# MLP bias as a weight row, norm affine in the copy, padded gate bias, maximum by reduction, rotation as two sums, and a new order of stages

## The diff under test

- The b2 bias becomes a row of the second MLP weight (row 341). The matching hidden row is 1: a zero column of w1, an offset of 1 and a gelu row set to 1 by GpSimd. The 16 separate bias matmuls go.
- The MLP norm's gain and offset are applied by ScalarE as it copies the transposed input. The scaling of w1 and the 24 matmuls that folded the offset into b1 go.
- The gate bias matmul reads 128 rows (3 with values, the others zero) where it read 3.
- The lower bound of the sums of squares is taken by a reduction over pairs (sum, 1e-24), where a tensor_scalar did it.
- The rotation on GpSimd is two additions of half the width, where it was one with a reversed axis.
- The inputs of all four sequences are loaded first, then the mLSTM weights in four pieces, all by SyncE's queue.
- SLOTS and BANKS are new: every engine's order of stages differs.

The new tables are cut to a few lines here.

```diff
+HIDP = HID + 1
+KB = [128, 128, HIDP - 256]
...
-BIAS_ROWS = 96
+BIAS_ROWS = 128
...
     "setup": {
         "picks": (None, None, None, (  0,), None),
-        "split_biases": (None, None, (  9,), None, (  0,)),
-        "masks": (None, None, None, (  2,), None),
-        "scale_weights": (None, (  6,), None, (  7,), None),
-        "fold_biases": (( 16,), None, ( 15,), None, None),
-        "scale_tables": (None, None, None, (  8,), None),
+        "split_biases": (None, None, ( 10,), None, (  0,)),
+        "masks": (None, None, None, (  5,), None),
+        "fold_biases": (( 13,), None, ( 12,), None, None),
+        "scale_weights": (None, None, None, (  6,), None),
+        "scale_tables": (None, None, None, (  7,), None),
...
-        "heads_q": (( 11,   2,  56,  37), (  8,   4,  30,  19), None, None, None),
...
+        "heads_k": (( 10,   2,  47,  33), None, ( 11,   8,  37,  26), None, None),
...
+        "heads_q": (( 11,   5,  66,   8), (  7,   4,  38,   5), None, None, None),
...
-        "mlp_down": ((236, 216, 237, 238), None, (225, 204, 228, 231), None, None),
...
+        "mlp_down": ((228, 231, 238, 237), None, (215, 222, 231, 229), None, None),
...
-    "0123456710452360457123452367104523104567123045671320567341025761012570612354706154263704623462150762",
...
+    "0123456701243567043567043657064537061425370641253706412536720415367204367210567021437045621506407634",
...
-        ones_bf = sb("ones_bf", [SPLIT, P], BF16)
+        ones_bf = sb("ones_bf", [P, P], BF16)
...
-        w1_sb = sb("w1_sb", [C, DEPTH, 2 * HID])
+        w1_sb = sb("w1_sb", [C, DEPTH, 2, HIDP])
         w2_sb = sb("w2_sb", [P, DEPTH, 3, C])
-        b1_c = sb("b1_c", [P, 2 * DEPTH, 3])
+        b1_c = cols[:, B1:B1 + 6 * DEPTH].rearrange("p (w k) -> p w k", k=3)
         rot = sb("rot", [P, DEPTH, NT, 2, 2, D])
 
-        NB = HD + DEPTH * C
+        NB = HD
         bias_n = sb("bias_n", [BIAS_ROWS, NB // BIAS_ROWS])
         bias_rest = sb("bias_rest", [BIAS_ROWS, NB // BIAS_ROWS])
         bias_parts = sb("bias_parts", [BIAS_ROWS, SPLIT, NB // BIAS_ROWS], BF16)
-        bias3 = sb("bias3", [SPLIT, NB], BF16)
+        bias3 = sb("bias3", [P, NB], BF16)
...
-        ss = per_seq("ss", [P, NT, 2, H])
+        ss = per_seq("ss", [P, NT, 2 * H, 2])
...
-        w1_raw = lent[:, 0:DEPTH * 2 * HID].rearrange("p (l n) -> p l n", l=DEPTH)
-        at = DEPTH * 2 * HID
-        w_out_raw = lent[:, at:at + 4 * C].rearrange("p (k c) -> p k c", k=4)
-        at += 4 * C
+        w_out_raw = lent[:, 0:4 * C].rearrange("p (k c) -> p k c", k=4)
+        at = 4 * C
...
-        qk_loaded = sem("mlstm_qk_weights_loaded")
-        vo_loaded = sem("mlstm_vo_weights_loaded")
+        mw_loaded = [sem(f"mlstm_{name}_weights_loaded") for name in "qkvo"]
...
                 def mlp_up(b, l, k):
                     a, m = HB[k]
                     wait_evacuated(made[b, l, "nT"])
-                    once.wait(w1_ready, 1)
+                    once.wait(layer_loaded, 16 * 4)
                     use = claim((b, l, f"up{k}"))
-                    T.matmul(use.tile[0:m, 0:SEQ], w1_sb[:, l - 1, HID + a:HID + a + m], nT[b][:, :], start=True, stop=True)
-                    full(use, to_act, T.matmul(use.tile[0:m, SEQ:2 * SEQ], w1_sb[:, l - 1, a:a + m], nT[b][:, :],
-                                                    start=True, stop=True))
+                    T.matmul(use.tile[0:m, 0:SEQ], w1_sb[:, l - 1, 1, a:a + m], nT[b][:, :], start=True, stop=True)
+                    full(use, to_act, T.matmul(use.tile[0:KB[k], SEQ:2 * SEQ], w1_sb[:, l - 1, 0, a:a + KB[k]], nT[b][:, :],
+                                               start=True, stop=True))
...
                 def mlp_down(b, l):
                     use = claim((b, l, "down"))
                     for k in range(len(HB)):
                         wait_evacuated(made[b, l, f"up{k}"])
-                    bias = bias3[:, HD + (l - 1) * C:HD + l * C]
                     for t in range(NT):
                         o = use.tile[:, t * C:(t + 1) * C]
-                        for k, (a, m) in enumerate(HB):
-                            T.matmul(o, hid[b][0:m, k, t * P:(t + 1) * P], w2_sb[0:m, l - 1, k, :], start=(k == 0), stop=False)
-                        last = T.matmul(o, ones_bf[:, :], bias, start=False, stop=True)
+                        for k, m in enumerate(KB):
+                            last = T.matmul(o, hid[b][0:m, k, t * P:(t + 1) * P], w2_sb[0:m, l - 1, k, :],
+                                            start=(k == 0), stop=(k == 2))
                     full(use, to_dve, last)
...
-                    full(o, to_dve, last)
-                    o = claim("b1")
-                    for l1 in range(DEPTH):
-                        for w in range(2):
-                            for k, (a, m) in enumerate(HB):
-                                c = (l1 * 2 + w) * 3 + k
-                                last = T.matmul(o.tile[0:m, c:c + 1], w1_raw[:, l1, w * HID + a:w * HID + a + m],
-                                                cols[:, LB + l1:LB + l1 + 1], start=True, stop=True)
                     full(o, to_dve, last)
...
-                load_x(0)
-                sp.dma_start(mw[:, 0:2, :], mlstm_w[:, 0:2, :]).then_inc(qk_loaded, 16)
-                load_x(1)
+                for b in range(SEQS):
+                    load_x(b)
+                for j in range(4):
+                    sp.dma_start(mw[:, j, :], mlstm_w[:, j, :]).then_inc(mw_loaded[j], 16)
                 sp.dma_start(bias_n[:, :], bias_rows).then_inc(bias_loaded, 16)
-                load_x(2)
-                load_x(3)
                 sp.dma_start(w_out_raw, w_out_in).then_inc(raw_loaded, 16)
-                sp.dma_start(w1_raw, w1).then_inc(raw_loaded, 16)
                 sp.dma_start(lent[:, tables_at:raw_end], rotary).then_inc(raw_loaded, 16)
                 sp.dma_start(wqkv_sb[:, :, :], wqkv).then_inc(layer_loaded, 16)
                 sp.dma_start(wo_sb[:, :, :, :], wo).then_inc(layer_loaded, 16)
+                sp.dma_start(w1_sb[:, :, :], w1).then_inc(layer_loaded, 16)
                 sp.dma_start(w2_sb[:, :, :, :], w2).then_inc(layer_loaded, 16)
 
                 def place_biases(b, l):
                     sp.wait_ge(parts_ready, 1)
+                    sp.wait_ge(rows_zeroed, 1)
...
+                    g.memset(bias3[:, :], 0.0).then_inc(rows_zeroed, 1)
...
+                    g.memset(gel[b][:, 2, :], 1.0)
...
                     p = prod[place(products, b, l, "query", t, 2)[0]]
-                    straight_half = p[:, 0, :, :, :].rearrange("p w h (u d) -> p (w h) u d", u=2)
-                    crossed_half = p[:, 1, :, :, :].rearrange("p w h (u d) -> p (w h) u d", u=2)[:, :, ::-1, :]
-                    g.tensor_tensor(rotr[j][:, :, :, :].rearrange("p w h (u d) -> p (w h) u d", u=2), straight_half,
-                                    crossed_half, ALU.add).then_inc(prod_read.sem, 1)
-                    prod_read.next()
+                    for half in range(2):
+                        a, o = half * 32, 32 - half * 32
+                        ins = g.tensor_tensor(rotr[j][:, :, :, a:a + 32].rearrange("p w h d -> p (w h) d"),
+                                              p[:, 0, :, :, a:a + 32].rearrange("p w h d -> p (w h) d"),
+                                              p[:, 1, :, :, o:o + 32].rearrange("p w h d -> p (w h) d"), ALU.add)
+                        ins.then_inc(prod_read.sem, 1)
+                        prod_read.next()
 
                 def inverse_norms(b, l, t):
                     pool.wait_ge(ss_ready[b].sem, ss_ready[b].next())
-                    g.tensor_tensor(rs[b][:, t, :, :], ss[b][:, t, :, :], minus_half[:, :].unsqueeze(1).broadcast_to([P, 2, H]),
+                    g.tensor_tensor(rs[b][:, t, :, :], rs[b][:, t, :, :], minus_half[:, :].unsqueeze(1).broadcast_to([P, 2, H]),
                                     ALU.pow).then_inc(norms_ready[b].sem, 1)
 
                 def scale_rotated(b, l, t):
...
                     use = made[b, l, "nT"][0]
-                    A.activation(nT[b][:, :], wait_full(use)[:, 0:SEQ], ACT.Copy).then_inc(use.free, 1)
+                    if l == MLSTM:
+                        A.activation(nT[b][:, :], wait_full(use)[:, 0:SEQ], ACT.Copy).then_inc(use.free, 1)
+                        return
+                    once.wait(gates_loaded, 16)
+                    A.activation(nT[b][:, :], wait_full(use)[:, 0:SEQ], ACT.Identity, scale=cols[:, LG + l - 1:LG + l],
+                                 bias=cols[:, LB + l - 1:LB + l]).then_inc(use.free, 1)
...
-                def scale_w1(b, l):
-                    once.wait(raw_loaded, 16 * 3)
-                    once.wait(gates_loaded, 16)
-                    for l1 in range(DEPTH):
-                        ins = A.activation(w1_sb[:, l1, :], w1_raw[:, l1, :], ACT.Copy, scale=cols[:, LG + l1:LG + l1 + 1])
-                    ins.then_inc(w1_ready, 1)
-
```

(126 more changed lines are left out.)

13 lines of the change are left out of this document (removed), and 118 rows, old and new, of the table SLOTS.

## The computation

```python
# block 1: mLSTM, 8 heads of 64
o_g = sigmoid(x @ Wo.T + bo)          # bo is the gate bias
h = h / maximum(abs(sum(n * q)), 1) * o_g
out = layernorm(h) * ln_g + ln_b ; out = out @ W_out.T

# block 2: two layers of
def l2norm(t): return t / clip(norm(t), 1e-12)
q, k, v = split(shift_token(x) @ wqkv)
q, k = rotary_xpos(l2norm(q) * qs, l2norm(k) * ks)   # q*cos*scale + rotate_half(q)*sin*scale
x = x + local_attention(q, k, v) @ wo                # window 64
h = layernorm(shift_token(x)) * lg + lb
a, g = split(h @ w1 + b1)                            # 341 each
x = x + (a * gelu(g)) @ w2 + b2
```

## Baseline

| what | us |
|---|---|
| median of 3 runs (lowest, highest) | 283.36 (283.15, 283.86) |
| the profiled execution's own time | 282.48 |
| its span, slowest of 8 cores | 280.5 |
| span of the other cores | 278.0 to 279.4 |
| TensorE matmul busy | 254.3 (91%) |
| GpSimd busy | 193.1 (69%) |
| VectorE busy | 191.0 (68%) |
| ScalarE busy | 176.1 (63%) |

### One profiled run, no edit

The page is one execution under the profiler, slowest core; times in us unless marked ns, Lnnn a source line. Parts: engine busy times, 40 slices in busy tenths (PEclk is TensorE's granted clock), DMA queues, the critical chain, the costliest instruction groups (busy, mean ns, idle before and its releaser), DMA issues.

```text
span 280.5 us, 6365 instructions; the slowest of 8 cores (278.0 to 280.5 us)
## 1 busy us (share of the span) xinstructions
PE 254.3 (91%) x2482; PEld 184.9 (66%) x2482; DVE 191.0 (68%) x398; ACT 176.1 (63%) x523; POOL 193.1 (69%) x167
## 2 busy tenths in 40 slices
PE   0199999999999999997999999999999999799892
PEld 0077664886565587764687668586767768589681
DVE  1336316767899788879995888586989693352376
ACT  1028816447572665485878896789887899674330
POOL 5312531255479996989999999968999999841212
PEclk9999979999999999999999999999999999799996
DMA  6991000000000002001001100201000020200001
GB/s 171 278 308 36 4 0 1 6 0 6 14 1 2 0 4 58 12 20 21 0 2 30 28 1 16 64 0 28 12 9 2 13 56 22 49 0 13 9 21 56
DMA packets 10366, 9.65 MB, mean 34 GB/s; under 512 B 6112, under 2 KB 8288, under 8 KB 10208
## 3 DMA queue, kind: packets, MB, share of 16 engines
q1 hardware_dynamic: 10048, 8.57, 11.6%
q10 hardware_dynamic: 288, 0.67, 1.0%
HBM read 5.56 MB, written 0.52 MB: 22 GB/s over the span
## 4 chain that ended last, share of the span: by engine, by line
PE 63%; POOL 19%; DVE 7%; issue 4%; DMA 4%; SPq 1%; ACT 1%; POOLq 0%; DVEq 0%
PE bank L599 9%; POOL rs L912 6%; PE bank L506 6%; PE bank L494 6%; PE bank L589 5%; POOL rotr L906 5%; PE bank L676 4%; PE bank L641 3%; POOL rotr L921 3%; POOL work L927 3%; DMA x_in<-x 3%; PE bank L561 3%; PE bank L535 3%; PE bank L631 3%; PE bank L653 2%
## 5 line engine op out<-in xcount | busy, mean ns | idle before, releaser
L1043 ACT ACTIVATE work<-bank,nbias 128x128 f32<-128x128 f32 x128 | 45.4, 381 | 7.4 <-DVE nbias L1268 7.4
L599 PE MATMUL bank<-wqkv_sb,nT 128*128 128x512 f32 x96 | 47.7, 609 | 0.7 <-ACT work L1043 0.7
L912 POOL TENSOR_TENSOR rs<-ss,minus_half 128x16 f32<-128x16 f32 x16 | 46.5, 2907 | 0.4
L906 POOL TENSOR_TENSOR rotr<-prod 128x1024 f32<-128x1024 f32 x16 | 37.8, 2362 | 7.0 <-DVE prod L1255 7.0
L1255 DVE TENSOR_TENSOR prod<-bank,rot 128x1024 f32<-128x1024 f32 x32 | 38.4, 1212 | 4.5 <-ACT sqr L1026 4.3
L927 POOL TENSOR_TENSOR work<-work,rden 128x1024 f32<-128x1024 f32 x16 | 30.3, 1896 | 7.0 <-DVE rden L1280 7.0
L921 POOL TENSOR_TENSOR rotr<-rotr,rs 128x1024 f32<-128x1024 f32 x16 | 30.4, 1901 | 1.0
L1043 ACT ACTIVATION_READ_ACCUMULATOR work<-bank,nbias 128x1 f32 x128 | 28.3, 221 | 0.0
L871 POOL TENSOR_SCALAR veps<-stats 128x2 f32<-128x2 f32 x24 | 4.7, 195 | 32.0 <-DVE stats L1127 32.0
L1026 ACT ACTIVATE sqr<-bank 128x512 f32<-128x512 f32 x32 | 19.5, 610 | 10.4 <-PE bank L599 10.3
L887 POOL TENSOR_SCALAR_AFFINE_SELECT work<-work 128x512 f32<-128x512 f32 x16 | 9.7, 637 | 22.6 <-ACT work L1007 22.6
(11 more groups left out here) (139 smaller groups left out, 610.1 us busy)
## 6 DMA issues: line engine op xcount, KB each, us to landing
work<-v SPq DMA_DIRECT2D x16, 128.0 KB, 2.4
wqkv_sb<-wqkv_in SPq DMA_DIRECT2D x1, 1536.0 KB, 10.5
stream<-stream SPq DMA_DIRECT2D x16, 56.0 KB, 2.0
work<-w_in SPq DMA_DIRECT2D x1, 682.0 KB, 8.5
x_in<-x SPq DMA_DIRECT2D x4, 128.0 KB, 8.7
mw<-mlstm_w_in ACTq DMA_DIRECT2D x1, 512.0 KB, 6.8
mw<-mlstm_w_in SPq DMA_DIRECT2D x1, 512.0 KB, 7.7
wo_sb<-wo_in SPq DMA_DIRECT2D x1, 512.0 KB, 10.5
```

What stands on the lines that cost most here:

```text
L599: T.matmul(use.tile[:, :], nT[b][:, t * P:(t + 1) * P], wqkv_sb[:, l - 1, w * HD:(w + 1) * HD], start=True, stop=True))
L906: g.tensor_tensor(rotr[j][:, :, :, :].rearrange("p w h (u d) -> p (w h) u d", u=2), straight_half, crossed_half, ALU.add).then_inc(prod_re ...
L912: g.tensor_tensor(rs[b][:, t, :, :], ss[b][:, t, :, :], minus_half[:, :].unsqueeze(1).broadcast_to([P, 2, H]), ALU.pow).then_inc(norms_rea ...
L1043: ins = A.activation(probs[b][t][:, h, :], use.tile[:, j * P:(j + 1) * P], ACT.Exp, bias=nbias[b][:, t, h:h + 1], accum_out=rsum[b][:, t, ...
```

## Measured

New time over old: 1.0489, so slower.

| | us |
|---|---|
| before, median (lowest, highest) | 283.25 (282.86, 283.86) |
| changed kernel, median (lowest, highest) | 297.13 (296.42, 297.91) |
| ratio | 1.0489 (95% interval 1.0452 to 1.0525) |

The change made the kernel 4.9% slower, where 2.8% faster was forecast.

A forecast was written before the change was run, and what follows sets the result against it. The prediction took TensorE's matmuls to bound the kernel, with GpSimd close behind. TensorE 5, start 2, and lighter engines with the new order 1 summed to 8 us off 283.4, or 275.4 us, between 268.0 and 282.0.

The forecast's parts named there:

- TensorE, 5 us less: On TensorE, removing the 24 offset-folding matmuls and the 16 bias matmuls was to save about 5 us.
- the 16 bias matmuls: TensorE's separate bias matmuls, 3.6 us at 225 ns each, were counted as 2.6 us saved when pipelined.
- The fold: The 24 TensorE matmuls that folded the offset, one unbroken 2.29 us piece of the chain of waits, were to go.
- the gate bias over 128 rows: TensorE's gate bias matmul over 128 rows instead of 3 should cost the same, since the columns are unchanged.
- Start, 2 us earlier: At the chain's beginning, the 9.07 us input load was estimated to land 2 us earlier with all inputs first.
- GpSimd's rotation, 4 us less: On GpSimd, two half-width additions of about 1050 ns each instead of 2362 ns, 16 times: 4 us less.
- The memsets: New memsets on GpSimd were to take back roughly 2 us of the rotation's saving.
- VectorE's lower bound, 11 us less: On VectorE, a small reduction near 200 ns instead of 916 ns was to save some 11 us in all.
- The sum of the operations: For the whole change, 5 + 2 + 1 = 8 us off 283.4, or 275.4 us.
- The order, together with lighter engines 1 us of gain: In TensorE's 4.5 us of gaps in the two middle stretches, new order and lighter engines together were given 1 us.
- a rival at 0.11: Stages ahead of their data grow TensorE's middle gaps from 4.5 to about 14 us, giving 285 us; slower had chance 0.11.

## Afterwards

### Why the prediction was wrong

The main cause of the measured outcome is the new order of stages. With the old order put back and every new operation kept, the kernel took 274.4 us, against 283.2 before it and 297.1 with both. So the change is 8.8 us of gain from operations and loads and 23 us of loss from the order.

- *TensorE, 5 us less.* Right in direction, too small in size. On two cores with the same mean clock (0.994) TensorE was busy 243.2 us with the new operations in the old order, and 252.4 before. Counted from start to start, the eight second MLP products with their bias took 1.94 to 2.05 us each and now take 1.34 to 1.45, together 4.8 us where 2.6 was counted for the 16 bias matmuls. The fold gave its 2.3 us. And the gate bias over 128 rows, which was to cost the same, saves 2 us: its matmul itself takes 379 ns for 384, but its neighbours follow it sooner. A pair of gate products with their biases takes 2.15 us from start to start, for 2.64 before, and there are four. These three make 9.1 of the 9.2 us.
- *Start, 2 us earlier.* Right in size, not in its path: the first large products began at 11.44 us for 14.02. The input was there in 3.6 us from its issue, for 8.7, and what the products wait for is now the first weight.
- *GpSimd's rotation, 4 us less.* Wrong. An addition of half the width took 1277 ns, not the 1050 ns of the multiply that it was priced by, so the pair takes 2.55 us for 2.36 and GpSimd has 2.3 us more to do. It mattered little: with one addition put back in the new order the time was 295.4 us for 297.1. The memsets were 1.7 us, for the 2 forecast.
- *VectorE's lower bound, 11 us less.* Right: 186 ns for 916, 3.0 us for 14.7.
- *The sum of the operations.* 275.4 us was forecast for the whole change; 274.4 was measured for all of it but the order. That is closer than its terms deserve. TensorE's saving was some 4 us more than counted, and the gaps in the middle, which lighter engines were to close, grew even in the old order, from 4.5 to 6.7 us between 150 and 250 us. The misses cancel.
- *The order, together with lighter engines 1 us of gain.* This is the step that failed. It gave the order no price of its own, and left the harm to a rival at 0.11. The rival named the right mechanism, stages ahead of their data, and the right size of TensorE's gaps between 150 and 250 us: they grew from 4.5 to 13.7 us, for the 14 named. Its 285 us was still 12 too low, because it counted idle time in two stretches alone. The gaps outside them grew too, and the same matmuls got slower: of the 23.0 us between the spans of the two orders with equal operations, 13.0 are idle time and 10.0 are matmuls at a lower mean clock (0.950 for 0.988).

How the order costs this is shown by one stage. In the old order, with the transposition of sequence 3's second tile in layer 2 moved ahead of three stages on TensorE alone, so that it followed its first tile's scores at once, the kernel took 281.4 us for 274.4. The tile arrived at 216.4 us in both; TensorE waited 4.20 us for it in place of 0.50 and did 4 us of independent work afterwards, some of it at a slower rate. VectorE waited 8.89 us for that work, and GpSimd 6.63 us for what stood behind it in VectorE's list. In the new order TensorE waits 4.10 and 3.63 us at two places where the transposition follows the scores at once, and 2.50 us at one with three stages between them where there were eight: 10.2 us together. In the old order its longest such wait is 1.50 us.

GpSimd's load does not explain it. With the power of the norms left out (42 us less on GpSimd) the new order came down by some 6 us and the old one by 4, and TensorE's gaps stayed in the same three parts of its list, two of them now ending on ScalarE and one on VectorE. A higher clock alone bought nothing either: with the three waits partly filled by useless transpositions the clock went from between 0.949 and 0.965 to between 0.964 and 0.978 on the cores that compare, and their spans (291.7 to 293.5 us, for 290.5 to 295.8) show no gain of 3 us. As the fill was partial, what the clock costs by itself stays open.

This could be suspected from the diff. TensorE's places are the first bracket, one for each sequence, here for layer 2:

```diff
-        "scores0": ((173, 151, 209, 192), (143, 117, 177, 161), (158, 136, 192, 177), None, None),
-        "rotated1": ((181, 154, 211, 196), (144, 123, 178, 162), None, None, None),
...
+        "scores0": ((169, 149, 205, 198), (132, 115, 172, 163), (153, 134, 191, 182), None, None),
+        "rotated1": ((170, 155, 208, 199), (136, 120, 174, 164), None, None, None),
```

Sequence 0's scores and second rotated tile stand at 169 and 170, where they stood at 173 and 181; sequence 3's at 198 and 199, where they stood at 192 and 196. The tile passes through a sum of 2.4 us and these two steps on GpSimd, which was over 90% busy (the kernel before):

```profile
L912 POOL TENSOR_TENSOR rs<-ss,minus_half 128x16 f32<-128x16 f32 x16 | 46.5, 2907 | 0.4
L921 POOL TENSOR_TENSOR rotr<-rotr,rs 128x1024 f32<-128x1024 f32 x16 | 30.4, 1901 | 1.0
```

Two neighbouring places with 7 us of another engine's serial work behind the second are a wait unless that engine is far enough ahead. Sequence 0 has such a pair in layer 1 too (87 and 88, for 89 and 101), and there TensorE did not wait: GpSimd ended the tile at 107.8 us and TensorE came to it at 108.95. So the distance in the table points at places to look at; whether one waits depends on where the other engine stands then.

What stays open: of the 23 us, one such stage was isolated, at 7.0 us. That the other places make up the rest is argued from their waits, not shown; the same move for sequence 0's stage was not run. The new order also makes VectorE's norm instructions slower, by 6 us in all for the 16 of the stream (734 ns each for 342); what of the loss goes through them was not isolated. Nor is it known whether the table of banks has a share of its own, or why the same order costs 30 us with the old operations.

### What to carry to other kernels

Price a new order of work by itself, as a change of its own: here its 23 us outweighed 9 us of real savings. For every stage that moves, count the independent work between it and its producer in the consumer's list and compare that with the producer's serial chain in the rows; where the work is shorter and the producer isn't ahead already, expect a wait. Its price can be more than the wait, since whoever feeds on the work behind it starves next (a wait longer by 3.7 us became 7.0 us here). When operations and order change together, time them apart before either is judged.

### What the runs showed of the hardware

**Small VectorE operations that wait out a GpSimd instruction.** The 916 ns of the old lower bound were mostly not work. The same instruction took from 175 to 2385 ns; duration min, median, max in the kernel before, and its replacement in the changed one:

```profile
L1263 DVE TENSOR_SCALAR ss<-ss x16: 175/990/2385, 80.0 to 231.8; 128x16 f32<-128x16 f32 x16
```

```profile
L1246 DVE TENSOR_REDUCE rs<-ss x16: 186/186/188, 75.6 to 238.9; 128x16 f32<-128x32 f32 x16
```

A long one beside GpSimd, kernel before:

```profile
172.81 2.38 DVE L1263 TENSOR_SCALAR ss<-ss 128x16 f32<-128x16 f32 x1
```

```profile
172.81 2.36 POOL L906 TENSOR_TENSOR rotr<-prod 128x1024 f32<-128x1024 f32 x1
```

They start and end together. In the changed kernel the reduction took 186 to 188 ns each time, but the norm's tensor_scalar was long where it starts just as GpSimd takes up its next operation:

```profile
203.44 3.77 DVE L1120 TENSOR_SCALAR th<-stream,stats,rstd 128x128 f32<-128x128 f32 x2 [0.89 <-POOL rstd L863]
```

```profile
203.37 1.90 POOL L915 TENSOR_TENSOR rotr<-rotr,rs 128x1024 f32<-128x1024 f32 x1
205.23 1.90 POOL L921 TENSOR_TENSOR work<-work,rden 128x1024 f32<-128x1024 f32 x1
```

Two instructions of some 340 ns took 3.77 us, the length of two GpSimd multiplies. The Trainium skill ("SBUF — State Buffer", section "SBUF: two separate sides") says that VectorE and GpSimd share a pair of ports by an exclusive lock held for the whole instruction, for VectorE operations in a mode that uses both ports or with two SBUF inputs. These rows agree for the tensor_scalar, at 2.38 beside 2.36 us. The order decides how much is paid: with the same operations in the order of before, the same 16 norm instructions averaged 342 ns, in the new one 734.

**TensorE's clock behind waits.** On the slowest core the granted clock of 215 to 225 us was 0.67 in the kernel with the pulled stage, behind the wait of 4.20 us, and 1.00 without it; on the seven others it was 0.83 and 1.00:

```profile
215.00:225.00 10.00, 7.06 (x34) 6.30 (x34) 3.16 (x7) 1.90 (x7) 3.37 (x3) 0.67 0.04 9
```

```profile
215.00:225.00 10.00, 9.01 (x88) 6.22 (x87) 8.81 (x16) 8.31 (x33) 9.77 (x8) 1.00 0.21 47
```

A mean of 0.67 is a part of the stretch at 1.2 GHz and the rest at 2.4: the output product behind the wait took 3.57 us, then projections ran at 1.02 us as ever. The Trainium skill ("TensorE: Matmul & The Clock Gate", section "What's actually happening") says that the lower clock is the resting state and that activity lifts it; the fall behind the idle time agrees, at 3.57 for 2.05 us.

**Two halves of an addition.** 512 elements a partition took GpSimd 1277 ns as an addition of two tensors in runs of 32 elements, and 1050 ns as a multiply by a broadcast factor with runs of 64; 1024 elements took 2362 ns as an addition with the reversed halves in one instruction. Which of these differences counts was not parted, so price a GpSimd operation by a row of the same operation with its own access pattern.

**A bias matmul of 3 rows between matmuls of 128.** It is no longer itself, but the next matmul starts later behind it. Before:

```profile
30.04 0.38 PE L509 MATMUL bank<-bias,ones_bf 3*128 3x512 bf16 x1
30.35 1.12 PE L506 MATMUL bank<-mw,nT 128*128 128x512 f32 x2
```

With 128 rows, 125 of them zero (new operations, order of before):

```profile
28.70 0.38 PE L507 MATMUL bank<-bias,ones_bf 128*128 128x512 bf16 x1
28.91 1.02 PE L504 MATMUL bank<-mw,nT 128*128 128x512 f32 x2
```

The next matmul follows after 0.31 us in one and 0.21 in the other. The mean duration of a group does not show this; the starts do.
